# Query rows as three bf16 parts, and an edge softmax without mask and with a separator row per head

**Trace summary.** One profiled execution on the slowest core, in us unless ns is written; L12 is line 12 of the kernel. 1 busy time (PEld: TensorE's weight loads), 2 busy tenths in 40 slices (PEclk: granted clock), 3 DMA queues, 4 the chain that ended last, 5 costly groups with the idle time before them and its releaser, 6 DMA issues. The chain is left out here.

```text
span 2708.0 us, 50917 instructions
## 1 busy us (share of the span) xinstructions
PE 2154.4 (80%) x8980; PEld 1468.0 (54%) x8981; DVE 2079.9 (77%) x6467; ACT 1316.1 (49%) x4776; POOL 1423.1 (53%) x1563
## 2 busy tenths in 40 slices
PE   7999856777877878777787778748999998388980
PEld 3444533555554555555554555537888887266760
DVE  5766436999999999999999999936878887344546
ACT  2222301767766776667766677733434343122320
POOL 2333006766666666666666666314767777244440
PEclk9999976999999999999999999978999999699995
DMA  3333106876667666666666667342222222233338
GB/s 124 119 116 118 37 27 201 234 208 193 192 195 205 201 186 195 197 199 194 190 196 198 194 190 206 104 125 83 73 62 68 67 76 59 64 94 95 102 86 290
DMA packets 196244, 390.09 MB, mean 144 GB/s; under 512 B 41501, under 2 KB 113453, under 8 KB 196065
## 3 DMA queue, kind: packets, MB, share of 16 engines
q0 software_dynamic: 97024, 259.51, 34.1%
q1 hardware_dynamic: 89962, 120.95, 13.8%
q10 hardware_dynamic: 9079, 7.96, 0.9%
HBM read 326.99 MB, written 61.11 MB: 143 GB/s over the span
## 5 line engine op out<-in xcount | busy, mean ns | idle before, releaser
L899 POOL DMA_INDIRECT e_kv<-kv_rows,e_idx x880 | 861.0, 978 | 503.9 <-ACT e_wv L1081 229.0
L1081 ACT ACTIVATE e_wv<-e_kv,e_ex 128x65 f32<-128x65 f32 x3520 | 872.0, 337 | 127.0 <-PE e_pa L1144 123.9
L1134 PE MATMUL e_pq<-slots,e_ohT 125*128 x1760 | 506.2, 412 | 70.1 <-DVE e_ohT L931 51.9
L1144 PE MATMUL e_pa<-e_wv,e_oh 128*125 128x260 f32 x1760 | 504.7, 410 | 13.7 <-ACT e_wv L1081 4.4
L1134 PEld LDWEIGHTS e_pq<-slots,e_ohT 125*128 125x128 f32 x1760 | 321.3, 198 | 222.4 <-issue 186.9
L943 DVE TENSOR_TENSOR e_prod<-e_pq,e_kv 128x512 f32<-128x512 f32 x440 | 297.9, 677 | 71.3 <-issue 52.3
L1144 PEld LDWEIGHTS e_pa<-e_wv,e_oh 128*125 128x125 f32 x1760 | 302.6, 192 | 77.9 <-ACT e_wv L1081 14.1
L949 DVE TENSOR_REDUCE e_score<-e_prod 128x8 f32<-128x512 f32 x440 | 297.4, 676 | 5.0 <-issue 3.2
L1843 POOL DMA_INDIRECT expert_rows<-m_y,m_dest x108 | 127.8, 1183 | 188.7 <-DVE m_y L1925 181.6
L964 DVE SCALAR_TENSOR_TENSOR slots<-slots,e_keep,e_pa 125x260 f32 x440 | 208.8, 475 | 13.9 <-PE e_pa L1144 7.5
L1697 PE MATMUL d_pffn<-d_W,d_fT 128*125 128x256 f32 x800 | 191.4, 389 | 0.0
(11 more groups left out here) (292 smaller groups left out, 3327.5 us busy)
## 6 DMA issues: line engine op xcount, KB each, us to landing
e_rb<-step_rows SPq DMA_DIRECT2D x55, 512.0 KB, 5.4
e_kv<-kv_rows,e_idx POOLq DMA_INDIRECT x880, 3.9
m_tk<-token_rows SPq DMA_DIRECT2D x108, 126.0 KB
kv_rows<-n_kv SPq DMA_DIRECT2D x50, 252.0 KB
f_ya<-expert_rows SPq DMA_DIRECT2D x25, 448.0 KB
n_xt<-in_x_dram SPq DMA_DIRECT2D x25, 250.0 KB
skip_rows<-n_s SPq DMA_DIRECT2D x50, 125.0 KB
mixq_rows<-n_qm SPq DMA_DIRECT2D x50, 125.0 KB
```

Of the source, the lines that this page charges most:

```text
L899: pool.indirect_dma_start(out=kv[:, k.ring, s, j, :], out_offset=None, in_=kv_d[:, :], in_offset=bass.IndirectOffsetOnAxis(ap=idx[:, k.rin ...
L1081: m = act.activation(w4[:, j, h, :], kv[:, k.ring, s, j, D + h * VH:D + (h + 1) * VH], ACT.Copy, scale=ex[:, k.ring, h, 2 * s + j:2 * s + ...
L1134: m = pe.matmul(pq[s % 2][0:EP, j * D:(j + 1) * D], ohT[:, s % OR, j, :], c.slots[:, ds(n + 1, 1), 0:D].rearrange("p a d -> p (a d)"), sta ...
L1144: m = pe.matmul(pa[s % 2][0:P, 0:SLOT], oh[:, s % OR, j, :], wv[:, k.place(s), j, :], start=j == 0, stop=j == 1)
```

**Timings so far.**

- time, median of 3: 2703.62 us (2701.97 to 2707.28)
- the profiled execution: 2709.7 us, span 2708.0 us
- busy over the span: PE 80%, DVE 77%, ACT 49%, POOL 53%
- edge stage, 1200 to 1700 us: PE 396.93, DVE 466.62, ACT 351.23, POOL 325.13 us of 500
- node stage, 60 to 340 us: PE 269.41, DVE 176.59, ACT 74.86, POOL 71.75 us of 280

**Task.**

```python
# N=6250 nodes, E=100000 edges (dst sorted), HID=256, H=4 heads of D=64
q = (x @ Wq + bq).reshape(n, H, D)
k = (x @ Wk + bk).reshape(n, H, D)
v = (x @ Wv + bv).reshape(n, H, D)
qi = q[dst]
kj = k[src]
vj = v[src]
alpha = jnp.sum(qi * kj, axis=-1) / jnp.sqrt(jnp.float32(D))
m = jax.ops.segment_max(alpha, dst, num_segments=n)
ex = jnp.exp(alpha - m[dst])
denom = jax.ops.segment_sum(ex, dst, num_segments=n)
a = ex / (denom[dst] + 1e-16)
out = jax.ops.segment_sum(a[..., None] * vj, dst, num_segments=n)
```

**Patch.** The node stage writes `q` no longer into `slots` but cuts it exactly into three bf16 parts (high, middle, low): ScalarE rounds, GpSimd subtracts, ScalarE rounds the rest, GpSimd subtracts again, and ScalarE's queue stores the parts to DRAM, each step of that some tiles behind the projection. During `step_tables` ScalarE's queue loads all parts back into `slots`, whose pitch grows from 260 to 384 words. In the edge stage `ohT` is bf16, and each query row block is the sum of three bf16 products in place of one float32 product. The ring of gathered rows shrinks from 24 to 20 steps, that of weighted values grows from 3 to 4, and the step rows come in halves of a chunk. The softmax's mask is gone; each head gets a 17th column that always holds a break and the score NEG, so that the rows of a chunk's 68 columns can be scanned in one stretch and read one place shifted; that replaces several row copies. The staging of the gather indices moves from VectorE to a DMA.

```diff
-R = H * T
+TD = T + 1
+R = H * TD
-RING = 3
+RING = 5
+KVR = 20
+WR = 4
+QP = 3
+PITCH = QP * D // 2
+QL = 5
@@ node_phase, VectorE
-                dve.tensor_tensor(c.slots[:, ds(n + 1, 1), 0:D].rearrange("p a d -> p (a d)"),
-                                  pqk[0:P, 0:D], bias[:, 0, :], ALU.add)
+                wait(dve, s_rest, n - GU + 1)
+                dve.tensor_tensor(qf[:, Lagged(g, j, 0).half, :], pqk[0:P, 0:D], bias[:, 0, :], ALU.add).then_inc(s_qf, 1)
@@ node_phase, GpSimd (lag: tiles behind)
+            def q_rest(g, j):
+                t = Lagged(g, j, 2)
...
+                    pool.tensor_tensor(qr[:, t.half, :], qf[:, t.half, :], qp[:, t.pos, 0, :], ALU.subtract).then_inc(s_rest, 1)
+            def q_low(g, j):
+                t = Lagged(g, j, 4)
...
+                    pool.tensor_tensor(qp[:, t.pos, 2, :], qr[:, t.half, :], qp[:, t.pos, 1, :], ALU.subtract).then_inc(s_lo, 1)
@@ node_phase, ScalarE
+            def q_high(g, j):
+                t = Lagged(g, j, 1)
...
+                    act.activation(qp[:, t.pos, 0, :], qf[:, t.half, :], ACT.Copy).then_inc(s_hi, 1)
+            def q_middle(g, j):
+                t = Lagged(g, j, 3)
...
+                    act.activation(qp[:, t.pos, 1, :], qr[:, t.half, :], ACT.Copy).then_inc(s_mid, 1)
+            def store_q(g, j):
+                t = Lagged(g, j, 6)
...
+                    act.dma_start(q_d[ds(t.n * P, P), :], qp[:, t.pos, :, :].rearrange("p a d -> p (a d)")
+                                  ).then_inc(s_qo[t.pos], 16)
@@ step_tables
+            for g in range(QL):
+                for lo, hi in ((0, 112), (112, P)):
+                    act.dma_start(c.slots[lo:hi, 1 + g * (NT // QL):1 + (g + 1) * (NT // QL), :].bitcast(BF16),
+                                  q_rows[g, lo:hi, :, :]).then_inc(st.q_in[min(g, 1)], 16)
@@ edge_phase, GpSimd
-                    wait(pool, S["weighted"], (k.c - RING) * SPC + s + 1)
+                    wait(pool, S["weighted"], k.c * SPC + s - KVR + 1)
@@ edge_phase, VectorE
-            def stage_idx(k):
-                dve.tensor_copy(idx[:, k.ring, :], st.src[:, ds(k.c * T, T)]).then_inc(S["idx_staged"], 1)
@@ softmax_stage, VectorE
-                if s == 0:
-                    dve.wait_ge(S["scored"], (k.c + 1) * SPC)
-                    wait(dve, S["scoreT"], k.c)
-                    dve.tensor_tensor(masked[:, :, :], score[:, k.ring, :, :],
-                                      st.mask[:, ds(k.c * T, T)].unsqueeze(1).broadcast_to([EP, H, T]),
-                                      ALU.add).then_inc(S["masked"], 1)
-                        dve.tensor_copy(row[:, RF1, :, 0], row[:, RFO, :, T])
-                    dve.tensor_copy(row[:, RF1, :, 1:T + 1], rows3[:, 0, :, :])
-                    dve.tensor_copy(row[:, RB0, :, 0:T], rows3[:, 2, :, :])
-                    dve.tensor_copy(row[:, RF0, :, 1:T + 1], rows3[:, 1, :, :]).then_inc(S["fwd_rows"], 1)
+                    dve.tensor_copy(row[:, RF0:RB0 + 1, 1:R + 1], rows3).then_inc(S["fwd_rows"], 1)
                     dve.wait_ge(S["fwd_rows"], 3 * k.c + 1)
+                        dve.tensor_copy(row[:, RF1, 0:R:TD], row[:, RFO, T:R + 1:TD]).then_inc(S["fwd_rows"], 1)
                     dve.wait_ge(S["fwd_rows"], 3 * k.c + 2)
-                    dve.tensor_copy(before[:, :, :], row[:, RFO, :, 0:T]).then_inc(S["fwd_rows"], 1)
+                    dve.tensor_tensor_scan(row[:, RFO, 0:R + 1], row[:, RF0, 0:R + 1], row[:, RF1, 0:R + 1], NEG,
+                                           ALU.add, ALU.max).then_inc(S["fwd_rows"], 1)
@@ stage 5, VectorE
-                    dve.wait_ge(S["bwd_rows"], 3 * k.c + 2)
-                    dve.tensor_copy(before[:, :, :], row[:, RBO, :, 1:T + 1]).then_inc(S["bwd_rows"], 1)
@@ edge_phase, TensorE
-                    m = pe.matmul(pq[s % 2][0:EP, j * D:(j + 1) * D], ohT[:, s % OR, j, :],
-                                  c.slots[:, ds(n + 1, 1), 0:D].rearrange("p a d -> p (a d)"), start=True, stop=True)
+                    for part in range(QP):
+                        m = pe.matmul(pq[s % 2][0:EP, j * D:(j + 1) * D], ohT[:, s % OR, j, :],
+                                      c.slots[:, ds(n + 1, 1), part * D // 2:(part + 1) * D // 2]
+                                      .rearrange("p a d -> p (a d)").bitcast(BF16), start=part == 0, stop=part == QP - 1)
```

More of the change, by code:

```diff
@@ L137, in __init__, with add_slots, there @@
         self.lane = sb("lane", [128, 1])
-        self.slots = sb("slots", [P, NT + 1, SLOT])
         self.mixmat = sb("mixmat", [128, KC, D])
+    def add_slots(self, ctx, nc):
+        self.slots = ctx.enter_context(nc.sbuf_tensor("slots", [P, NT + 1, PITCH], F32))
+class Lagged:
+    def __init__(self, g, j, lag):
+        m = 2 * g.off + j - lag
+        self.n, self.turn = 2 * GU * g.k + m, g.k + m // (2 * GU)
+        self.pos, self.half = m % (2 * GU), m % GU
+    def there(self):
+        return not isinstance(self.n, int) or 0 <= self.n < NT
 class Group:
@@ L199, in node_phase @@
         s1 = sb("s1", [P, 2, D])
+        qf = sb("qf", [P, GU, D])
+        qr = sb("qr", [P, GU, D])
+        qp = sb("qp", [P, 2 * GU, QP, D], BF16)
         eq = sb("eq", [P, 2, D])
@@ L235, in node_phase @@
         s_qk = sem("qk_taken")
+        s_qf, s_hi, s_rest, s_mid, s_lo = (sem(n) for n in ("q_made", "q_high", "q_rest", "q_middle", "q_low"))
+        s_qo = [sem(f"q_out{b}") for b in range(2 * GU)]
         s_vs = sem("vs_taken")
@@ L301, in _ @@
                     sp.wait_ge(s[b], 16 * (NT // 2))
+            for b in range(2 * GU):
+                sp.wait_ge(s_qo[b], 16 * ((NT + 2 * GU - 1 - b) // (2 * GU)))
         @block.vector
@@ L441, in with_bias @@
                 pool.tensor_tensor(xnb[:, j, :], xn[:, g.b, j, :], bias[:, 3, :], ALU.add).then_inc(s_xnb, 1)
+            def q_rest(g, j):
+                t = Lagged(g, j, 2)
+                if t.there():
+                    pool.wait_ge(s_hi, t.n + 1)
+                    wait(pool, s_lo, t.n - GU + 1)
+                    pool.tensor_tensor(qr[:, t.half, :], qf[:, t.half, :], qp[:, t.pos, 0, :], ALU.subtract).then_inc(s_rest, 1)
+            def q_low(g, j):
+                t = Lagged(g, j, 4)
+                if t.there():
+                    pool.wait_ge(s_mid, t.n + 1)
+                    pool.tensor_tensor(qp[:, t.pos, 2, :], qr[:, t.half, :], qp[:, t.pos, 1, :], ALU.subtract).then_inc(s_lo, 1)
             def mixq(n, j, turn):
@@ L458, in body @@
                     with_bias(g.plus(1), 0)
+                for j in range(2):
+                    q_low(g, j)
+                    q_rest(g, j)
             reciprocal_root(Group(0, 0))
@@ L464, in _ @@
             mixq(NT - 1, 1, NGR - 1)
+            for n in range(NT, NT + 4):
+                q_low(Group(0, n // 2), n % 2)
+                q_rest(Group(0, n // 2), n % 2)
         @block.scalar
@@ L483, in keep_turned @@
                                ACT.Copy).then_inc(s_Tc, 1)
+            def q_high(g, j):
+                t = Lagged(g, j, 1)
+                if t.there():
+                    act.wait_ge(s_qf, t.n + 1)
+                    wait(act, s_qo[t.pos], 16 * t.turn)
+                    act.activation(qp[:, t.pos, 0, :], qf[:, t.half, :], ACT.Copy).then_inc(s_hi, 1)
+            def q_middle(g, j):
+                t = Lagged(g, j, 3)
+                if t.there():
+                    act.wait_ge(s_rest, t.n + 1)
+                    act.activation(qp[:, t.pos, 1, :], qr[:, t.half, :], ACT.Copy).then_inc(s_mid, 1)
+            def store_q(g, j):
+                t = Lagged(g, j, 6)
+                if t.there():
+                    act.wait_ge(s_lo, t.n + 1)
+                    act.dma_start(q_d[ds(t.n * P, P), :], qp[:, t.pos, :, :].rearrange("p a d -> p (a d)")
+                                  ).then_inc(s_qo[t.pos], 16)
             def body(g):
@@ L489, in body @@
                         keep_turned(n + 1, 1 - j)
+                    q_high(g, j)
+                    q_middle(g, j)
+                    store_q(g, j)
                     act.wait_ge(s_eqr, n + 1)
@@ L499, in _ @@
             group_bodies(act, body)
+            for n in range(NT, NT + 6):
+                q_high(Group(0, n // 2), n % 2)
+                q_middle(Group(0, n // 2), n % 2)
+                store_q(Group(0, n // 2), n % 2)
             def keyexp(k, b):
@@ L604, in within, with place, lap @@
         return not isinstance(self.c, int) or low <= self.c < high
-    def place(self, s):
-        return (self.off * SPC + s) % RING
+    def place(self, s, ring):
+        return (self.off * SPC + s) % ring
+    def lap(self, s, ring):
+        return RING * SPC // ring * self.i + (self.off * SPC + s) // ring
     def step(self, s):
@@ L621, in chunk_bodies, with chunk_turns @@
         body(Chunk(0, c))
-    turns = (NCH - 2 * RING) // RING
-    with eng.Fori(1, turns + 1) as i:
+    turns = NCH // RING - 1
+    with eng.Fori(1, turns) as i:
         for u in range(RING):
```

(112 more changed lines are left out.)

40 lines of the change are left out of this document (20 added, 20 removed).

**Effect.** Run time went down by 0.75%.

The kernel after takes 2683.8 us (median of 4; 2680.5 to 2686.1) against 2703.3 us before: a ratio of 0.9925, with a 95% interval of 0.9907 to 0.9942. It is faster by under 1%: by 20 us and not by the 92 us that were forecast.

The account below looks back on a forecast made before the run. VectorE was taken to bound the edge stage and TensorE the node stage. From 2703.6 us, 114 came off VectorE's work, 15 went back for gathers and 6 for draining and loading: 2611 us, range 2570 to 2655.

Parts of the forecast that it names:

- cutting q into parts fits beside the node stage: Node stage: TensorE busy 269 of 280 us, ScalarE and GpSimd about 75 each, so the cutting was to fit beside it.
- Draining and loading the parts: End of node stage and before the first chunks: draining parts and loading 9.6 MB back, estimated to cost 6 us.
- a gain of 99 us: Edge stage: 114 us saved on VectorE, less 15 us taken back for the gathers.
- The small operations off VectorE: Edge stage: mask, index copy and two shifted row copies leave VectorE, saving some 0.8 us per chunk, 43 us.
- The merged row copy: Edge stage, VectorE: merged row copies counted as nothing, since their chain now waits twice.
- The bf16 one-hot with its shorter product: Edge stage: one-hot from 362 to 200 ns, saving 71 us; the shorter TensorE product itself brings nothing.
- The gathers taking 15 us back: Edge stage, GpSimd: gathers nearly fill the 22.1 us chunk and may start only shortly before their scores, costing 15 us.
- the shorter ring would stretch the chunk to 24.8 us: Edge stage rival: gather latency becomes a wait in each chunk, time about 2740 us; chance given for slower 0.05.

**Why the prediction was wrong.**

The forecast was 2611 us, in a range of 2570 to 2655; measured were 2683.8 us, 20 us below before.

**The step that failed: that cutting q into parts fits beside the node stage, and so costs nothing there.** It was argued from TensorE being busy 269 of 280 us and ScalarE and GpSimd only 75 each. That was right for the engines and left out the DMA. Before the change the DMA engines already stood at a share of 0.33 and 118 GB/s in the node loop (the 0.28 and 98 GB/s of the longer stretch that the forecast was read from hold 50 us behind the loop), and the parts add 187.5 KB to the 627 KB that each tile moves. After the change the share is 0.33 again, at 121 GB/s, and the node loop takes 325.7 us instead of 264.3. The main cause of the outcome is this 61 us, and runs show that it is the bytes of the store, moved as rows of 125 partitions: the same bytes, added alone to the kernel before from a constant tile, lengthened its loop by 70.9 us and the kernel by 67 us; all the rounding and subtracting with an eighth of the bytes left the loop at 265.8 us; and the same store sent as 112 and 13 rows brought the loop to 285.9 us and the kernel to 2644.7 us, with the DMA share at 0.43. A share of a third that doesn't move when bytes are added was the ceiling, not slack: in the edge stage the same engines reach 0.75.

The packets in the traces show how few transfers ran side by side. From 60 to 280 us, before the change and after it, five packets were in flight 70% of the time and six or seven nearly all the rest; with the store sent as 112 and 13 rows it was up to 17.

This agrees with the Trainium skill, "DMA: Bandwidth & Descriptors", section "Why a DMA increments its semaphore by 16 and not by 1": a transfer issued by SyncE or ScalarE is spread over the largest number of engines up to 16 that divides the slowest dimension of both its sides. By that rule, as an estimate, 125 rows use 5 of 16 engines, a share of 0.31 (the traces have 0.33), 112 rows use 16, and 13 rows 13.

**The chain of waits was not the cause.** The trace after shows TensorE waiting for ScalarE, ScalarE for GpSimd and GpSimd for the landing of `mixq_rows`. GpSimd's wait for that store was there before the change too, 100.4 us in 220 us, and cost nothing, as TensorE was busy throughout. With the same chain of work and few bytes the pace was the old one, so the chain only carried the lateness of the stores. TensorE's granted clock in these 220 us fell from 1.00 to 0.97, and it was 0.95 with the bytes alone but 1.00 with the work alone: it fell where TensorE idled, and was no cause of its own.

**Draining and loading the parts, taken as 6 us.** The two places lost 12.9 us in the traces: 5.1 between the node loop and the end of that stage, 7.8 at the start of the edge stage. With the work alone, an eighth of the bytes stored and nothing loaded, 5.5 us of that remained (2.8 and 2.7), so draining and loading account for some 7 us: the size was about right, and the other 5.5 us were not foreseen.

**The edge stage: the right sum from wrong terms, by luck.** Forecast was a gain of 99 us, and 95.8 came. The small operations off VectorE (mask, index copy, two row copies) were taken as 43 us. 71 us come without the bf16 parts, and less the 24 of the turns 47 are left; these hold the new rings and scans as well, and no run parts them. The merged row copy was rightly counted as nothing: VectorE is held 0.57 us by the four copies before and 0.59 us by the two after. The bf16 one-hot with its shorter product, taken as 71 us, brought 25 (the kernel with float32 queries needs 1248.3 us for this stage and the changed kernel 1223.2): the operation fell from 362 to 286 ns, not to 200. The smaller number of loop turns, 24 us by the gaps, wasn't in the forecast at all. It stood in the trace before as a gap of 3.3 us on VectorE in every third chunk. So that the sum came out is luck: the one-hot was put 46 us too high, the turns (24 us) were left out, the gathers were put 15 us too high as a cost, and the small operations some 4 us too low.

**The gathers taking 15 us back.** They took nothing that shows: between the turns of the loop a chunk takes 21.8 to 22.2 us, VectorE is busy 478 of 500 us, and GpSimd still fits its sixteen gathers, 1.25 us apart, in 20 us. That the shorter ring would stretch the chunk to 24.8 us did not come about.

**What to carry to other kernels.**

Before adding a transfer to a stage, look at the stage's DMA share as well as at the engines, and at how many rows each transfer has: a share that sits flat far below the 0.75 reached elsewhere, here 0.33 with rows of 125, can be the limit already, and bytes added there lengthen the stage. Here 30% more bytes per tile made the loop 23% longer. Where rows come in an awkward number, split off a part that divides well; here that alone was worth 39 us, for one of the transfers. Where a long wait heads a chain of engines, add the suspected bytes alone and the suspected work alone, since the chain looks the same whichever of them is at fault.

**What the runs showed of the hardware.**

- Transfers of 125 rows held the DMA at a share of 0.33 and 118 to 121 GB/s, with two issuing queues as with one: the bytes went from 627 to 814.5 KB per tile, and the rate stayed. With one of the transfers sent as 112 and 13 rows it was 0.43 and 141 GB/s.
- At each turn of a long unrolled loop VectorE, which had nothing to wait for by the profile, stood still 3.1 to 3.7 us: 51.0 us in 15 turns before, 26.7 us in 8 after. The Trainium skill, "Runtime: NRT & Kernel Launch", section "Instruction fetch mechanics", says that a taken branch to a page outside the fetched window makes the engine wait for the fetch. The gaps fit that; no run here shows that they are it.
- VectorE's comparison of 256 bf16 columns with a scalar takes 362 ns with float32 out and 286 ns with bf16 out.
